# Second cross attention of a two-layer perceiver: 72 gathered key rows for each eight tokens, in place of all 257 keys of a batch item

### What is the reference?

```python
        kv_c = kv @ W_kvc
        q_c = q @ W_dq
...
        k_rope = kv_c @ W_kr
        q_rope = _rope(q_rope, lq)
        k_rope = _rope(k_rope, lk)
        scale = 1.0 / np.sqrt(HD + R).astype(np.float32)
        scores = (jnp.einsum('bhqd,bkhd->bhqk', q_nope, k_nope) + jnp.einsum('bhqr,bkr->bhqk', q_rope, k_rope)) * scale
        k_ids = jnp.arange(lk)[None, None, :]
        qs = seg_id[:, :, None]
        good = (k_ids <= qs) & (k_ids >= qs - LOOKBACK)
        scores = jnp.where(good[:, None, :, :], scores, NEG)
        attn = jax.nn.softmax(scores, axis=-1)
        out = jnp.einsum('bhqk,bkhd->bqhd', attn, v).reshape(b, lq, H * HD)
        return out @ W_o
```

### What was edited?

The rotated keys of a tile and its last key row (with the mean of the key rows, for tokens whose index is outside the context) are stored to a DRAM scratch. For each eight tokens of a batch item GpSimd gathers 8 x 9 = 72 key rows from it, by indices made on GpSimd: 16 gathers of 72 rows for each tile, 32 in all. The gathered rows are rotated by position on VectorE and transposed on TensorE. Queries come out of their product already transposed, so the queries' rotation and transposes go. The scores of a batch item are four products of 128 rows by 72 keys in one PSUM bank, and the softmax is done for 288 columns at a time. The order of all stages is new. Indices arrive in another layout, and VectorE now sums the context rows.

```diff
-STEPS = BT * 2
+WIN = LOOKBACK + 1
+GT8 = 8
+WROWS = GT8 * WIN
+GROUPS = P // GT8
+GB4 = GROUPS // BT
+ROWS_T = 8 * (P + 2)
...
+a.krope3/0 w.klrope/1 a.krope/0 w.store/0 a.av0_out/0 a.at0_2/1 a.at0_3/1 a.krope2/1 a.krope3/1 a.krope/1 p.value1/0
+a.av0/1 w.mask/0 a.av0_T/1 w.store/1 w.gather0/0 w.gather1/0 a.scale3/0 p.query/0 a.normf/0 a.av0_out/1 a.up0/0
+a.up0_1/0 w.gather2/0 a.scale3/1 a.up1/0 a.up1_1/0 a.up2/0 a.normf/1 a.up2_1/0 w.gather3/0 w.gather0/1 w.rot0/0
+a.up0/1 a.up0_1/1 a.down0/0 a.down1/0 a.down2/0 w.kT0/0 b.stats/0 b.scale0/0 a.up1/1 w.rot1/0 w.gather1/1 a.up1_1/1
+a.up2/1 b.normq/0 a.up2_1/1 b.qc/0 w.gather2/1 w.gather3/1 w.kT1/0 b.q0/0 b.q1/0 b.q2/0 w.rot0/1 b.q3/0 b.s0/0 b.s1/0
+b.n0/0 a.down0/1 a.down1/1 a.down2/1 b.stats/1 b.p0/0 b.s2/0 b.scale0/1 b.n1/0 b.normq/1 w.kT0/1 w.rot1/1 b.p1/0
...
-            my.PT = [view(LT, 3332 + 1024 * k, 8, P) for k in range(2)]
-            my.VLT = my.stat["b"][:, 32:32 + BT]
-            my.KLm = LT[0:BT, 4872:4872 + BT * KVC].rearrange("p (a b) -> p a b", a=BT)
+            free = my.CT[:].rearrange("p c b k -> p (c b k)")
+            my.mask = view(free, 0, GROUPS, WROWS)
+            my.EX = [view(free, (GROUPS + k * GB4) * WROWS, GB4, WROWS) for k in range(2)]
+            my.lag = view(free, (GROUPS + 2 * GB4) * WROWS, GROUPS, WIN)
+            my.QT = view(LT, 1284, GROUPS, P)
+            my.PT = [LT[0:WROWS, 3332 + 512 * k:3332 + 512 * (k + 1)] for k in range(2)]
...
+                    step(pool.tensor_scalar(m, k, float(P), float(1 - 8 * P), ALU.is_ge, MUL))
...
+                yield "w.store"
+
+                mine = keyrows[ROWS_T * t:ROWS_T * (t + 1)]
+                pool.wait_ge(*at(t, "krope"))
                 pool.wait_ge(*at(t, "kleft2"))
-                pool.tensor_tensor(my.KLm, my.KL[:, 0:KVC].unsqueeze(1).to_broadcast([BT, BT, KVC]),
-                                   ident[0:BT, 0:BT].unsqueeze(2).to_broadcast([BT, BT, KVC]), MUL).then_inc(sem(t, "klm"), 1)
-                yield "b.scale0"
-
-                rstd(t, "b", 0)
-                for g in range(4):
-                    yield f"b.rope{g}"
-
-                    pool.wait_ge(*at(t, "qr2", g))
-                    pool.tensor_tensor(my.QR[:, 4 * g:4 * g + 4, KVC:P], my.QR[:, 4 * g:4 * g + 4, KVC:P], my.QRt[:, g % 2],
-                                       ADD).then_inc(sem(t, "qrope"), 1)
+                pool.dma_start(mine[0:8 * P].rearrange("(p a) d -> p a d", p=P), my.KR[:]).then_inc(keys_out[t], 16)
+                pool.dma_start(mine[8 * P:].rearrange("(i two) d -> i two d", two=2),
+                               my.KL[:, 0:P].unsqueeze(1).to_broadcast([2 * BT, 2, P])).then_inc(keys_out[t], 16)
+                for b in range(BT):
+                    yield f"w.gather{b}"
+
+                    if b == 0:
+                        pool.wait_ge(keys_out[t], 32)
+                    for g in range(GB4 * b, GB4 * (b + 1)):
+                        pool.indirect_dma_start(
+                            out=my.KW[:, g], out_offset=None, in_=keyrows,
+                            in_offset=bass.IndirectOffsetOnAxis(ap=widx[:, GROUPS * t + g:GROUPS * t + g + 1], axis=0),
+                        ).then_inc(window[t][b // 2], 16)
...
-                    yield f"b.keysT{half}"
-
-
-                    if half == 0:
...
-                        pe.wait_ge(*at(t, "qr2"))
-                    mm(my.PB[:, (g + 1) % 3], my.QCT, WQ[:, 4 * g:4 * g + 4], start=True, stop=True).then_inc(sem(t, "q_ps"), 1)
-                for g in range(4):
-                    yield f"b.qT{g}"
...
-                    if g < 3:
-                        pe.wait_ge(*at(t, "qr2", g + 1))
-                    else:
-                        pe.wait_ge(*at(t, "qT"))
-                    for h in range(4):
-                        last = tr(my.PB[:, (g + 2) % 3, h * P:(h + 1) * P], my.QR[:, 4 * g + h], ident)
-                    last.then_inc(sem(t, "qT_ps"), 1)
-
-                def scores(k, q):
-
-                    b, pb = divmod(k, 2)
-                    mm(my.PB[:, q, 0:T], my.QT[:, b, (2 * pb + q) * P:(2 * pb + q + 1) * P], my.KT[:, b],
-                       start=True, stop=True).then_inc(sem(t, "s_ps"), 1)
-
-                def probs_T(k, q):
-                    pe.wait_ge(*at(t, "pn", 2 * k + q))
-                    for tc in range(2):
-                        last = tr(my.PB[:, 2, (2 * q + tc) * P:(2 * q + tc + 1) * P], my.EX[k % 2][:, q, tc * P:(tc + 1) * P], ident)
-                    if q == 1:
-                        last.then_inc(sem(t, "pT_ps"), 1)
+                        if t == 0:
+                            pe.wait_ge(s["query_w"], 1)
+                    if g == 2:
+                        pe.wait_ge(*at(t, "kT", 1))
...
+                def scores(b):
+                    for g in range(GB4):
+                        last = mm(my.PB[:, b % 2, g * WROWS:(g + 1) * WROWS], my.QT[:, GB4 * b + g], my.KT[:, GB4 * b + g],
+                                  start=True, stop=True)
+                    last.then_inc(sem(t, "s_ps"), 1)
+
+                def probs_T(b):
+                    pe.wait_ge(*at(t, "pn", b))
+                    for g in range(GB4):
+                        last = tr(my.PB[0:WROWS, 2, g * P:(g + 1) * P], my.EX[b % 2][:, g], ident)
+                    last.then_inc(sem(t, "pT_ps"), 1)
 
                 def outputs_T(b):
-
-                    pe.wait_ge(*at(t, "pT", 2 * b + 1))
-                    pe.wait_ge(*(at(t, "oT", b - 1) if b else at(t, "vshift")))
-                    for tc in range(2):
+                    pe.wait_ge(*at(t, "pT", b))
+                    if b > 0:
+                        pe.wait_ge(*at(t, "oT", b - 1))
+                    for g in range(GB4):
                         for q in range(2):
-                            last = mm(my.PO[q * KVC:(q + 1) * KVC, b % 2 * 2 * P:(b % 2 + 1) * 2 * P],
-                                      my.KR[:, 2 * b + tc, 0:KVC], my.PT[b % 2][:, 4 * q + 2 * tc:4 * q + 2 * tc + 2],
-                                      start=tc == 0, stop=tc == 1, tile_position=(0, q * KVC))
...
+                        if t == 0:
+                            pe.wait_ge(s["query_w"], 1)
+                    else:
+                        pe.wait_ge(*at(t, "kT"))
+                    for g in range(8):
+                        last = tr(my.PB[:, 1 + g // 4, g % 4 * WROWS:(g % 4 + 1) * WROWS], my.KW[:, 8 * half + g],
+                                  ident[0:WROWS, 0:WROWS])
+                    last.then_inc(sem(t, "kT_ps"), 1)
...
-                    if g == 0:
-                        act.wait_ge(*at(t, "ln_rstd_b"))
-                    act.activation(my.QR[:, 4 * g:4 * g + 4, 0:KVC], my.PB[:, (g + 1) % 3].rearrange("p (h d) -> p h d", d=P)[:, :, 0:KVC],
-                                   ACT.Copy, scale=my.ve["b"][:, 1:2]).then_inc(sem(t, "qlat"), 1)
-                for g in range(4):
-                    yield f"b.qT{g}"
-
-                    act.wait_ge(*at(t, "qT_ps", g))
-                    act.copy(my.QT.rearrange("p b (h s) -> p h b s", s=S)[:, 4 * g:4 * g + 4],
-                             my.PB[:, (g + 2) % 3].rearrange("p (h b s) -> p h b s", b=BT, s=S)).then_inc(sem(t, "qT"), 1)
-
-                def exps(k, q):
...
-                def maxima(k, q):
-                    dve.wait_ge(*at(t, "s_ps", 2 * k + q))
-                    m = 4 * (k % 2) + q
-                    if k == 0 and q == 0:
-                        dve.wait_ge(*at(t, "maskb"))
-                    dve.tensor_tensor_reduce(my.EX[k % 2][:, q], my.mask[:, k // 2], my.PB[:, q, 0:T], -1.0, 3e38, ADD, ALU.min,
-                                             my.stat["b"][:, m:m + 1]).then_inc(sem(t, "s_max"), 1)
...
+                def softened(b):
+                    ex = my.EX[b % 2]
+                    top = my.stat["b"][:, 4 * (b % 2):4 * (b % 2) + 4]
+                    dve.wait_ge(*at(t, "s_ps", b))
+                    if b == 0:
+                        dve.wait_ge(*at(t, "wmask"))
+                    if b > 1:
+                        dve.wait_ge(*at(t, "pT_ps", b - 2))
+                    dve.tensor_tensor(ex, my.PB[:, b % 2, 0:GB4 * WROWS].rearrange("p (g n) -> p g n", g=GB4),
+                                      my.mask[:, GB4 * b:GB4 * (b + 1)], ADD).then_inc(sem(t, "s_add"), 1)
+                    dve.wait_ge(*at(t, "s_add", b))
+                    dve.reduce_max(top, ex, AX.X).then_inc(sem(t, "s_max"), 1)
+                    dve.wait_ge(*at(t, "s_max", b))
+                    dve.tensor_tensor(ex, ex, top.unsqueeze(2).to_broadcast([P, GB4, WROWS]), SUB).then_inc(sem(t, "s_sub"), 1)
+
+                def normalise(b):
+                    ex = my.EX[b % 2]
+                    total = my.stat["b"][:, 8 + 4 * (b % 2):12 + 4 * (b % 2)]
+                    dve.wait_ge(*at(t, "e", b))
+                    dve.reduce_sum(total, ex, AX.X).then_inc(sem(t, "rsum"), 1)
+                    dve.wait_ge(*at(t, "rsum", b))
```

(162 more changed lines are left out.)

294 lines of the change are left out of this document (119 added, 175 removed).

### What did one profiled run look like?

One profiled execution on the slowest core, in us unless ns is written; L12 is line 12 of the kernel. 1 busy time (PEld: TensorE's weight loads), 2 busy tenths in 40 slices (PEclk: granted clock), 3 DMA queues, 4 the chain that ended last, 5 costly groups with the idle time before them and its releaser, 6 DMA issues.

```text
span 207.5 us, 4888 instructions; the slowest of 8 cores (203.7 to 207.5 us)
## 1 busy us (share of the span) xinstructions
PE 191.7 (92%) x1926; PEld 155.1 (75%) x1926; DVE 128.0 (62%) x469; ACT 95.0 (46%) x262; POOL 53.3 (26%) x118
## 2 busy tenths in 40 slices
PE   7988689869999999999999989999996997999994
PEld 7766377545998967567656768789985777999983
DVE  3477384569955395899997574245368276784400
ACT  2113298894417255778795262413251323235220
POOL 3015217969003053031000105341546012100000
PEclk9999999999999999999999999996997579999999
DMA  5999999980299426000000000000000000000000
GB/s 89 310 325 324 289 270 303 277 226 15 56 377 270 137 43 209 2 0 3 0 0 2 2 3 0 3 0 3 3 3 6 0 5 3 0 0 3 0 25 25
DMA packets 11336, 18.75 MB, mean 90 GB/s; under 512 B 1617, under 2 KB 8657, under 8 KB 11186
## 3 DMA queue, kind: packets, MB, share of 16 engines
q1 hardware_dynamic: 11314, 18.44, 29.6%
HBM read 18.18 MB, written 0.26 MB: 89 GB/s over the span
## 4 chain that ended last, share of the span: by engine, by line
PE 67%; SPq 14%; DMA 8%; DVE 7%; issue 2%; ACT 1%; DVEq 0%
PE psx L673 18%; DMA up<-in_W_qr 8%; SPq L460 7%; PE psx L928 6%; PE psx L934 5%; PE psx L1163 5%; PE psx L1008 5%; PE psx L1075 4%; SPq L480 4%; PE psx L944 3%; PE psx L982 3%; PE psx L912 3%; PE psx L869 3%; PE psx L716 2%; PE psx L922 2%
## 5 line engine op out<-in xcount | busy, mean ns | idle before, releaser
L673 PE MATMUL psx<-WM,XNT 128*128 128x176 f32 x128 | 20.7, 315 | 0.0
L673 PEld LDWEIGHTS psx<-WM,XNT 128*128 128x128 f32 x128 | 19.3, 190 | 0.4 <-DVE LT L1912 0.2
L1315 ACT ACTIVATE CT<-CT,stat_b 128x257 f32<-128x257 f32 x32 | 16.1, 506 | 7.4 <-DVE stat_b L1660 7.2
L928 PE MATMUL psx<-LT 128*128 128x257 f32 x64 | 17.0, 390 | 0.1
L1660 DVE CUSTOM_DVE_ANT_0 CT<-CT,psx 128x257 f32<-128x257 f32 x32 | 12.9, 421 | 3.9 <-PE psx L928 3.7
L673 PEld LDWEIGHTS psx<-XNT,W 128*128 128x128 f32 x112 | 13.4, 192 | 1.8 <-issue 1.8
L673 PE MATMUL psx<-XNT,W 128*128 128x128 f32 x112 | 14.0, 276 | 0.0
L1331 ACT COPY LT<-psx 128x512 f32<-128x512 f32 x16 | 9.3, 581 | 8.4 <-PE psx L934 8.4
L928 PEld LDWEIGHTS psx<-LT 128*128 128x128 f32 x64 | 10.8, 190 | 3.2 <-issue 1.5
L1422 ACT ACTIVATE LT<-psx,ve_c 128x176 f32<-128x176 f32 x16 | 6.5, 408 | 13.7 <-PE psx L673 13.7
L934 PE MATMUL psx<-C,CT 128*128 128x128 f32 x64 | 11.4, 285 | 0.9 <-DVE stat_b L1668 0.7
(11 more groups left out here) (284 smaller groups left out, 439.2 us busy)
## 6 DMA issues: line engine op xcount, KB each, us to landing
CT<-in_ctxT SPq DMA_DIRECT2D x4, 514.0 KB, 9.7
WM<-in_W_o SPq DMA_DIRECT2D x1, 2048.0 KB, 18.8
up<-in_W_up SPq DMA_DIRECT2D x1, 1792.0 KB, 14.1
WM<-in_W1T SPq DMA_DIRECT2D x1, 1408.0 KB, 6.1
WM<-in_W2T SPq DMA_DIRECT2D x1, 1408.0 KB, 11.0
WM<-in_W3T SPq DMA_DIRECT2D x1, 1408.0 KB, 15.1
W<-in_conv SPq DMA_DIRECT2D x1, 1280.0 KB, 7.0
W<-in_W_attn SPq DMA_DIRECT2D x1, 1024.0 KB, 11.4
```

The source lines that it names most:

```text
L673: last = mm(o, lhs(c), rhs(c), start=c == 0, stop=c == n - 1)
L928: mm(my.PB[:, q, 0:T], my.QT[:, b, (2 * pb + q) * P:(2 * pb + q + 1) * P], my.KT[:, b], start=True, stop=True).then_inc(sem(t, "s_ps"), 1)
L1315: act.activation(my.EX[k % 2][:, q], my.EX[k % 2][:, q], ACT.Exp, bias=my.stat["b"][:, m:m + 1], scale=-1.0, accum_out=my.stat["b"][:, m + ...
```

### How long did it take before?

| what | value |
|---|---|
| median of 3 runs | 209.62 us |
| lowest and highest | 208.61 and 210.36 us |
| the profiled execution's own time | 209.33 us |
| its span on the slowest core | 207.5 us |
| TensorE matmul busy | 191.7 us (92%) |
| VectorE busy | 128.0 us (62%) |
| ScalarE busy | 95.0 us (46%) |
| GpSimd busy | 53.3 us (26%) |
| share of the ending chain: TensorE, SyncE's queue, DMA, VectorE | 67%, 14%, 8%, 7% |

### What did the forecast say?

After loads end at 46.7 us, TensorE's own work was taken to bound the kernel through the second cross attention. 209.6 us minus 14 saved there plus 3 for the serial chain gave 199 us, range 191 to 209.

### Faster or slower?

The edit cost 12.7% of the run time.

The change made the kernel slower: 239.23 us, the median of 10 runs (234.9 to 242.22), against 209.78 us before. The ratio is 1.127, with a 95% interval from 1.122 to 1.133. The profiled execution took 236.48 us. Two cores tell the case: core 3, now the slowest, and core 7 on the other die, the slowest before.

A forecast was written before the change was run, and what follows sets the result against it.

The forecast's parts named there:

- TensorE loses 14 us: TensorE through the second cross attention: 34.3 us of products, transposes and output steps removed, about 20 us added.
- What leaves TensorE there counts nearly in full: From 46.7 us through the second cross attention TensorE has hardly a gap, so removed work shortens the kernel nearly fully.
- I give back 3 us: Allowance of 3 us because one batch item becomes a serial chain of about ten steps over three engines.
- GpSimd stands idle for 10.4 us, so the first gathers fit: GpSimd's idle 10.4 us before the third normalisation has room for the first gathers; their store adds a little to loads.
- The strongest way to be slower: 32 gathers holding GpSimd 1.7 us or more each delay second-tile keys and normalisations: 214 us; slower by over 1%, 0.15.
- about 10 us less: VectorE's net change: 24 us of maxima and normalising plus query rotation removed, some 22 us of wide steps added.
- a few: VectorE's added mask and sums, priced at a few us within some 22 us of wide steps.
- 209.6 - 14 + 3: Whole kernel: 209.6 us before, minus TensorE's 14 us, plus 3 us for the serial chain, giving 199 us.

### Why was the prediction wrong?

The prediction was 199 us, and the kernel takes 239.

**Main cause.** The gathers. With four plain copies of the same bytes in place of the 32 indirect gathers the kernel took 220.0 us and not 239.2, so the gathers cost about 19 us. A part is their series on GpSimd, 1.3 us each, 42 us in all, from 51 us on: on core 7 the first tile's feed-forward normalisation, ready at 56.1 us, ran at 64.2, and VectorE waited 5.2 us for gathered rows. Moving that normalisation ahead of four of the gathers didn't help (242.2 us). The other part is that other engines are held up on cores 0 to 3, those of one die: 16 gathers whose rows nobody waits for, issued when GpSimd was free, lengthened the kernel with plain copies from 220.0 to 229.0 us. What holds those engines is open, and how the 19 us divide between the two parts was not measured.

**Second cause.** TensorE's clock. With the plain copies the granted clock was still 0.50, the level of 1.2 GHz, on seven of eight cores from 95 to 105 us, behind a stretch in which TensorE waited on the softmax and stood idle once for 1.85 us; before the change that stretch had 1.00, that is 2.4 GHz, and TensorE was busy for 9.9 of the 10 us. Eight products without a use in each of two gaps kept it at 1.00 on all eight cores and took the kernel from 220.0 to 210.1 us. The Trainium skill, page "TensorE: Matmul & The Clock Gate", section "HAM oscillation — how this bites in real kernels", describes the same pattern, for a kernel that waits on transfers: TensorE is throttled again by its waits and starts the next work cold. The runs here agree on seven cores, with the numbers above; the eighth had the same gap and kept its clock until the next one.

Step by step:

- "TensorE loses 14 us": right in kind and a little small. The pieces measured at full clock are 0.86 us for four scores products, 0.44 for four transposes, 0.61 for an output step and 0.50 for eight key transposes. Eight of each of the first three and four of the last make 17.3 us, where 20 was estimated, against 34.3 removed: 17 us saved. Yet TensorE was busy for 187.7 us, hardly less than 191.7, as the products ran longer at the lower clock; with the gathers replaced and the gaps filled it was busy for 180.0 us on core 7, 4.0 of them filling.
- "What leaves TensorE there counts nearly in full" is a step that failed in the kernel as built. The work that left had been what filled TensorE, and once TensorE waits, the clock takes back what was saved. Without gathers and with filled gaps the stretch from the feed-forward's transposes to the last output products took 64.2 us on core 7 (63.0 to 127.2), against 80.9 before (52.0 to 132.9). That is 16.7 us less, though the new order may also have moved work out of the stretch.
- "I give back 3 us" for the serial softmax chain was far too small: filling two of its gaps, of 1.85 and 1.94 us, was worth 9.9 us, through the clock.
- "GpSimd stands idle for 10.4 us, so the first gathers fit" is the step that cost most. The gap existed, from 52 to 62 us, but the normalisation that ended it was the second tile's; the first tile's had run before it, at 45.9 us. In the new order the first tile's is ready at 56.1 us, in the midst of eight gathers that take 13 us, from 51.3 to 64.2, three of them lengthened to 1.9 to 2.3 us. Arithmetic with the number of gathers, and not with whether the first ones fit, was needed.
- The strongest way to be slower named a right mechanism, a series of gathers on GpSimd that delays the second tile's keys to 100 us and the normalisations between, with a wrong condition and too small a price: 1.7 us for each gather from 44 us on, and 214 us. On core 7 the last gather did end at 96.3 us, at 1.3 us each, because the series began only at 51.25 us: the second tile's key rotation and store stood in front of it on GpSimd. It had no term for the other engines held up, nor for the clock.
- VectorE, "about 10 us less", was busy for 129.3 us against 128.0. The mask and the sums, put at "a few", took 10 us on core 7. The sum had no term for VectorE.
- "209.6 - 14 + 3" left the new order out. Up to the feed-forward it is worse: even with plain copies the feed-forward's normalisation reached TensorE at 62 us, against 52.0. Three weight quantisations now stand before the residual sum on VectorE, where none stood before; that this is the reason is read from the timelines and was not tried. Leaving out the added sums over the context rows brought only 1.1 us.

Without the gathers and with the gaps filled the kernel took 210.1 us, level with before. On core 7 it is then 5.7 us ahead at the last output products of the second cross attention (127.2 against 132.9 us), but only 2.0 us at the end (205.5 against 207.5). The granted clock from 140 to 180 us is 0.74 there against 0.83 before (0.74 to 0.83 on the others, against 0.87 to 0.91); over 40 us this makes 3.6 us, an estimate, so it can account for most of what is lost again.

### What carries over to other kernels?

Price an indirect gather by the count: number of gathers times the time that one holds GpSimd and its gap, set against the moment at which the first consumer needs its rows, and look what else waits in GpSimd's queue. Where TensorE is full and at full clock, ask before removing its work what it will wait for then; here two gaps of 1.9 us cost 9.9 us, and cheap filling products got them back. When a change brings a new order as well, compare the two orders on the engine that is full in the early stage, apart from the change.

### What did the runs show of the hardware?

- A gather of 72 rows of 512 bytes held GpSimd for 0.94 us with 0.27 us between two, and 1.9 to 2.3 us where it coincided with long VectorE steps: the gather at 53.41 us (2.30 us) overlapped a quantisation step from 53.05 to 54.87, the one at 57.19 us (2.12 us) the building of the mask from 57.13 to 58.49. With the normalisation moved, three gathers were lengthened again (2.0 to 2.3 us). The Trainium skill, page "SBUF — State Buffer", section "SBUF: two separate sides", says that GpSimd can't write the descriptors of its transfers while VectorE holds the port pair they share; the trace agrees in these places, though no run here took VectorE's steps away to try it.
- Indirect gathers came with waits of ScalarE and VectorE that nothing recorded ended, up to 13.2 us long, on cores 0 to 3 only, in each of the three kernels with gathers. With plain copies in their place, issued by GpSimd too, there were none. The cause is open.
- The fall to half clock is not certain. With the same gap of 1.85 us seven cores fell and one didn't in the profiled execution of one kernel. In that of a nearly equal one three fell for 10 us and more, two for 3.5 us and three not at all.
